# Dividing attention's sums on VectorE between two block transposes, and taking the last norm's statistics one tile at a time

**Profile.** How to read it: one execution, slowest core, us unless ns; L and a number is a source line. 1 busy time by engine, 2 the same in 40 slices (tenths; PEclk the granted TensorE clock), 3 DMA queues, 4 the chain that set the end, 5 groups by cost and what they waited for, 6 DMA issues and landing times.

```text
span 1415.3 us, 24170 instructions
## 1 busy us (share of the span) xinstructions
PE 1360.5 (96%) x8372; PEld 1088.1 (77%) x8372; DVE 783.5 (55%) x2037; ACT 629.9 (45%) x1182; POOL 516.7 (37%) x485
## 2 busy tenths in 40 slices
PE   8999999999999999999999999999988999999994
PEld 6888888888888888888887778777766887776662
DVE  5787765333333333333466666665676586666662
ACT  4444441111111111111138777777787233777772
POOL 4554542202020202021336554445435112565662
PEclk9999999999999999999999999999999999999997
DMA  6000011001010101010100000000011834465553
GB/s 253 1 0 0 0 66 69 6 40 45 1 45 1 44 0 44 0 45 0 49 27 21 2 20 20 20 20 3 6 46 44 328 120 153 83 109 97 105 98 45
DMA packets 20535, 73.43 MB, mean 52 GB/s; under 512 B 2320, under 2 KB 3344, under 8 KB 18000
## 3 DMA queue, kind: packets, MB, share of 16 engines
q0 software_dynamic: 10176, 25.17, 9.1%
q1 hardware_dynamic: 10256, 46.93, 9.1%
HBM read 52.95 MB, written 19.14 MB: 51 GB/s over the span
## 4 chain that ended last, share of the span: by engine, by line
PE 84%; DVE 6%; ACT 3%; issue 2%; DMA 2%; POOL 1%; DVEq 0%; POOLq 0%; ACTq 0%
PE ps L768 21%; PE ps L770 20%; PE ps L769 20%; PE ps L1016 5%; PE ps L1218 5%; PE ps L1008 2%; PE ps L1040 2%; DVE den L1665 2%; DMA h_rows<-hd 1%; PE ps L1125 1%; ACT cols L1448 1%; ACT cols L1436 1%; PE ps L1188 1%; PE ps L1034 1%; PE ps L1054 1%
## 5 line engine op out<-in xcount | busy, mean ns | idle before, releaser
L768 PE MATMUL ps<-feat,wsplit 128*128 128x512 f32 (+1 forms) x672 | 247.2, 368 | 3.2 <-PE ps L770 2.1
L770 PE MATMUL ps<-feat,wsplit 128*128 128x512 f32 (+1 forms) x672 | 244.5, 364 | 0.0
L769 PE MATMUL ps<-feat,wsplit 128*128 128x512 f32 (+1 forms) x672 | 244.3, 364 | 0.0
L1300 ACT ACTIVATE sg<-ps 128x512 f32<-128x512 f32 x64 | 38.3, 598 | 369.6 <-PE ps L770 369.6
L1585 DVE TENSOR_TENSOR m_f<-ps,sg 128x512 f32<-128x512 f32 x64 | 44.2, 691 | 245.8 <-ACT sg L1300 245.8
L1850 DVE CUSTOM_DVE_ANT_0 cols<-ps,msk 128x256 f32<-128x256 f32 (+1 forms) x512 | 148.9, 353 | 54.1 <-PE ps L1008 33.7
L527 POOL CAST wsplit<-wraw 128x3072 fp32r<-128x3072 f32 x9 | 24.8, 2752 | 399.4 <-PEq L956 387.1
L768 PEld LDWEIGHTS ps<-feat,wsplit 128*128 128x128 f32 x672 | 126.6, 188 | 26.3 <-issue 6.6
L1436 ACT COPY cols<-ps 128x512 f32<-128x512 f32 x192 | 112.1, 585 | 76.7 <-PE ps L1016 76.6
L770 PEld LDWEIGHTS ps<-feat,wsplit 128*128 128x128 f32 x672 | 126.6, 188 | 20.1
L769 PEld LDWEIGHTS ps<-feat,wsplit 128*128 128x128 f32 x672 | 126.7, 188 | 19.7
(11 more groups left out here) (285 smaller groups left out, 3051.7 us busy)
## 6 DMA issues: line engine op xcount, KB each, us to landing
wraw<-weights SPq DMA_DIRECT2D x11, 1536.0 KB, 6.4
rawx<-weights SPq DMA_DIRECT2D x8, 1536.0 KB, 13.3
ctx_raw<-ctx_t SPq DMA_DIRECT2D x8, 512.0 KB, 4.6
h_rows<-hd POOLq DMA_DIRECT2D x16, 256.0 KB, 4.2
out<-acc SPq DMA_DIRECT2D x4, 1024.0 KB, 5.2
qkv_raw<-weights SPq DMA_DIRECT2D x6, 512.0 KB, 7.3
acc<-x SPq DMA_DIRECT2D x1, 3072.0 KB, 17.8
acc<-x SPq DMA_DIRECT2D x2, 512.0 KB, 6.9
```

The costliest lines, as they stand in the source:

```text
L768: nc.tensor.matmul(out_, w_hi, m_hi, start=first, stop=False)
L769: nc.tensor.matmul(out_, w_lo, m_hi, start=False, stop=False)
L770: return nc.tensor.matmul(out_, w_hi, m_lo, start=False, stop=last)
```

**Timings so far.**

- time, median of 3 runs: 1418.67 us (1416.2 to 1424.42)
- the profiled execution: 1417.02 us, span 1415.3 us
- mean granted TensorE clock: 0.992 of full speed
- PE busy: 1360.5 us, 96% of the span
- DVE busy: 783.5 us, 55%
- ACT busy: 629.9 us, 45%
- POOL busy: 516.7 us, 37%
- chain that ended last, by engine: PE 84%, DVE 6%, ACT 3%, issue 2%, DMA 2%, POOL 1%

**Reference program.**

```python
# 32 heads of 16 features in 8 groups: 4 heads of q share one head of k and v
scores = jnp.einsum('bnghd,bmgd->bnghm', q, k) / scale
scores = jnp.where(causal, jnp.where(pad, NEG_INF, scores), NEG_INF)
attn = jax.nn.softmax(scores, axis=-1)
out = jnp.einsum('bnghm,bmgd->bnghd', attn, v).reshape(B, S, D)
x = x + out @ w_o.T + b_o
# then _layernorm(x) over the 512 features goes to the router and the experts
```

**Patch.** DVE reads the sums straight from PSUM with a transpose of each 32 by 32 block, takes the reciprocals of the row sums, multiplies, and after the second half of a tile transposes the blocks back into the feature-major tile that POOL splits. PE's pieces n0 to n3, oT0 and oT1 and ACT's copies go, and with them their turns in the PSUM banks; the order of heads in the rows of the output weights is changed on the host to match. DVE does its reads at units 7, 11, 15 and 23. The statistics of the last norm go tile by tile: 8 tiles in the last batch but one, 6 in the last, 2 at the start of the experts; POOL makes the scales of the first two groups inside the last batch.

```diff
-TURNED = {1: "hT0", 2: "hT1", 10: "oT1", 18: "oT0"}
-SUMMED = {0: "n2", 3: "kT", 6: "v", 8: "n3", 11: "qT0", 12: "n0", 14: "wo1", 16: "n1", 19: "qT1", 22: "wo0"}
+TURNED = {1: "hT0", 2: "hT1"}
+SUMMED = {3: "kT", 6: "v", 11: "qT0", 14: "wo1", 19: "qT1", 22: "wo0"}
+HEADS_READ = {7: (-1, 3), 11: (0, 0), 15: (0, 1), 23: (0, 2)}
+STATS_AT = {BATCH - 2: {1: 0, 3: 1, 5: 2, 9: 3, 13: 4, 17: 5, 19: 6, 21: 7}, BATCH - 1: {1: 8, 3: 9, 5: 10, 9: 11, 13: 12, 19: 13}}
...
                 if s != 3 and s != 5:
-                    after(pe, c["o_raw"], 4 * b + (0, 1, 2, 2, 3)[s])
+                    after(pe, c["o_blk"], 4 * b + (0, 1, 2, 2, 3)[s])
...
-            def turn_o(b, t, bank):
-            def turn_back(b, n):
...
-            def copy_out(b, n):
...
             def heads_read(b, n):
                 t, two = n // 2, n % 2
-                dve.wait_ge(c["n_ps"], 4 * b + n + 1)
-                o32 = ps[:, 7, :].rearrange("p (i j d) -> p i j d", i=4, j=4)
-                r = rden[:, :].rearrange("p (i j o) -> p i j o", i=4, j=4)
-                nc.vector.reciprocal(r, o32[:, :, :, HD:HD + 1]).then_inc(c["rden"], 1)
+                dve.wait_ge(c["O"], SETS * b + GROUP_ENDS[n] + 1)
+                nc.vector.transpose(o_blk[:, :], ps[:, 6, :]).then_inc(c["o_blk"], 1)
+                dve.wait_ge(c["o_blk"], 4 * b + n + 1)
+                o32 = o_blk[:, :].rearrange("p (i d) -> p i d", d=2 * HD)
+                r = rden[:, :].rearrange("p (i o) -> p i o", o=1)
+                nc.vector.reciprocal(r, o32[:, :, HD:HD + 1]).then_inc(c["rden"], 1)
                 dve.wait_ge(c["rden"], 4 * b + n + 1)
...
-                nc.vector.tensor_tensor(dst, o32[:, :, :, 0:HD], r.broadcast_to([P, 4, 4, HD]), ALU.mult).then_inc(sum_read, 1)
+                dst = o_div[:, :].rearrange("p (i d) -> p i d", d=2 * HD)[:, :, two * HD:(two + 1) * HD]
+                nc.vector.tensor_tensor(dst, o32[:, :, 0:HD], r.broadcast_to([P, 16, HD]), ALU.mult).then_inc(c["o_div"], 1)
+                if two:
+                    dve.wait_ge(c["o_div"], 4 * b + n + 1)
...
+                    nc.vector.transpose(o_rawT[:, :], o_div[:, :]).then_inc(c["o_rawT"], 1)
...
-            def stats_group(q):
-                for t in range(TPG):
-                    chd.mark(nc.vector.bn_stats(stats_d[:, t, :], acc[:, TPG * q + t, :]))
-                chd.wait(chd.n)
-                for t in range(TPG):
-                    chd.mark(nc.vector.bn_aggr(mv_d[:, TPG * q + t, :], stats_d[:, t, :]))
-                chd.wait(chd.n)
-                dve.sem_inc(d["stats"], 1)
+            def stats_tile(t):
+                chd.link(nc.vector.bn_stats(stats_d[:, t % TPG, :], acc[:, t, :]))
+                chd.link(nc.vector.bn_aggr(mv_d[:, t, :], stats_d[:, t % TPG, :]))
+                if t % TPG == TPG - 1:
+                    dve.sem_inc(d["stats"], 1)
```

More of the change, by code:

```diff
@@ L117, in batch_of @@
         return LAST if int(name[1:]) < LAG else OWN
-    if name in ("n2", "n3", "oT1", "wo1"):
+    if name == "wo1":
         return LAST
-    return OWN if name in ("n0", "n1", "oT0", "wo0") else NEXT
+    return OWN if name == "wo0" else NEXT
 def turn_of(name, b):
@@ L313, in decoder_layer @@
         oT = at("oT", [P, TPB, 2, KB, P], F32R)
-        o_rawT = at("o_rawT", [P, D], F32)
+        place[0] += 4 * D
         bias = at("bias", [P, D], F32)
-        o_raw = at("o_raw", [P, 2, 512], F32)
+        o_blk = at("o_blk", [P, 512], F32)
+        o_div = at("o_div", [P, D], F32)
         hc = at("hc", [P, TPB, D], F32)
@@ L325, in decoder_layer @@
         region(raw1_at)
-        o_tok = at("o_tok", [P, TPB, D], F32)
+        o_rawT = at("o_rawT", [P, D], F32)
         cols = at("cols", [P, 2 * KB, BATCH * SEQ], F32, off=feat_at)
@@ L377, in decoder_layer @@
             kT_ps="batches with k^T in PSUM", v_ps="batches with v in PSUM", q_ps="halves of q^T in PSUM", first="the first batch's k, v and q in SBUF",
-            oT_ps="tiles of o transposed in PSUM", oT_hi="the last one's hi", oT="tiles of o transposed and split", wo_ps="tiles of the output projection in PSUM",
+            o_rawT="tiles of o, feature-major", oT_hi="the last one's hi", oT="tiles of o split", wo_ps="tiles of the output projection in PSUM",
             S="sets with scores in PSUM", mx="units with masked scores and their maximum", sub="units less their maximum", P="units of probabilities",
             PT_ps="units transposed in PSUM", O="sets summed over v",
-            o_raw="heads' sums copied out", n_ps="heads' sums transposed back", rden="their reciprocal row sums",
+            o_blk="heads' sums transposed by blocks", rden="their reciprocal row sums", o_div="heads' sums divided",
             pool="GpSimd's own small steps", dve="the vector engine's")
@@ L648, in oT_split @@
             def oT_split(b, t):
-                k, n = turn_of(f"oT{t}", b + t)
-                pool.wait_ge(turned[k], n + 1)
+                pool.wait_ge(c["o_rawT"], TPB * b + t + 1)
                 after(pool, c["wo_ps"], TPB * (b - 1) + t + 1)
@@ L667, in add_bias, with rstd_d @@
                     nc.gpsimd.tensor_tensor(out=acc[:, TPB * b + t, :], in0=acc[:, TPB * b + t, :], in1=bias[:, :], op=ALU.add).then_inc(c["biased"], 1)
+            ch = Chain(pool, d["pool"])
+            def rstd_d(q):
+                pool.wait_ge(d["stats"], q + 1)
+                t = slice(q * TPG, (q + 1) * TPG)
+                ch.link(nc.gpsimd.tensor_scalar(ln_d[:, t, 0:1], mv_d[:, t, 1:2], 1.0, LN_EPS, ALU.mult, ALU.add))
+                ch.link(nc.gpsimd.tensor_tensor(out=ln_d[:, t, 1:2], in0=ln_d[:, t, 0:1],
+                                                in1=half_neg[:, 0:TPG].rearrange("p (t o) -> p t o", o=1), op=ALU.pow))
+                pool.sem_inc(d["rstd"], 1)
             rstd_c(0)
@@ L693, in _ @@
                 if b + 1 == BATCH:
+                    for q in range(2):
+                        rstd_d(q)
                     split(0, SLOT_MOE // 2, base)
                 oT_split(b, 0)
[L696 to L704, removed]
             def store_h(t):
@@ L708, in store_h @@
                 pool.dma_start(h_rows[t * P:(t + 1) * P, :], hd[:, t % 2, :]).then_inc(h_stored[t % 2], 16)
-            for q in range(GROUPS - 1):
-                rstd_d(q)
+            rstd_d(2)
             for t in range(9):
@@ L1073, in turned_piece @@
                     turn_h(of, int(name[2]), ps[:, 4 + k, :])
-                elif name[0] == "o":
-                    turn_o(of, int(name[2]), ps[:, 4 + k, :])
                 else:
@@ L1083, in summed_piece @@
                     pe.sem_inc(sum_read, 1)
-                elif name[0] == "n":
-                    turn_back(of, int(name[1]))
                 elif name == "kT":
@@ L1235, in slots @@
                 mm.then_inc(d["inv"], 1)
-            summed_piece("n2", BATCH)
             turned_piece("p0", BATCH)
@@ L1250, in _ @@
             up_d(0)
-            for name in ("kT", "v", "n3"):
+            for name in ("kT", "v", "qT0"):
                 summed_piece(name, BATCH)
@@ L1259, in _ @@
                     up_d(1)
-                    turned_unit(BATCH - 1, UNITS - 1)
-                    turned_unit(BATCH - 1, UNITS - 2)
-                    turn_o(BATCH - 1, 1, ps[:, 5, :])
                     down_d(0)
-                    for name in ("qT0", "n0", "wo1"):
-                        summed_piece(name, BATCH)
+                    summed_piece("wo1", BATCH)
                     head_t(AHEAD)
@@ L1426, in turned_read @@
                     nc.scalar.copy(h_rawT[:, t, :], bank).then_inc(turned[k], 1)
[L1427 to L1431, removed]
                 else:
@@ L1449, in exps @@
                 ins.then_inc(c["P"], 1)
-            def copy_out(b, n):
-                act.wait_ge(c["O"], SETS * b + GROUP_ENDS[n] + 1)
-                after(act, c["n_ps"], 4 * b + n - 1)
-                nc.scalar.copy(o_raw[:, n % 2, :], ps[:, 6, :]).then_inc(c["o_raw"], 1)
             def hT_hi_d(g):
@@ L1472, in pass_c @@
                         exps(b - 1, UNITS - 2 + u)
[L1473 to L1476, removed]
                     if u in TURNED:
@@ L1543, in _ @@
             hT_hi_d(3)
-            copy_out(BATCH - 1, 3)
             silu_d(0)
@@ L1551, in _ @@
                     silu_d(1)
-                    act.wait_ge(c["oT_ps"], TPB * BATCH)
-                    nc.scalar.copy(oT[:, 1, 0, :, :], ps[:, 5, :].rearrange("p (k n) -> p k n", k=KB)).then_inc(c["oT_hi"], 1)
+                    act.wait_ge(c["o_rawT"], TPB * BATCH)
+                    nc.scalar.copy(oT[:, 1, 0, :, :], o_rawT[:, :].rearrange("p (k n) -> p k n", k=KB)).then_inc(c["oT_hi"], 1)
                     hT_hi_d(AHEAD)
@@ L1808, in heads_read @@
                 t, two = n // 2, n % 2
-                dve.wait_ge(c["n_ps"], 4 * b + n + 1)
-                o32 = ps[:, 7, :].rearrange("p (i j d) -> p i j d", i=4, j=4)
-                r = rden[:, :].rearrange("p (i j o) -> p i j o", i=4, j=4)
```

(36 more changed lines are left out.)

**Estimate beforehand.** PE was taken to pace attention, busy 44.06 of a batch's 44.6 us. Seven batches' 22 us plus the last batch's 8 made 30 us, so 1389 us, 2.1% faster; range 1379 to 1402 us.

**After the run.** The kernel needs nearly the same time, 0.37% less.

The kernel takes 1416.12 us (median of 20 runs, 1408.67 to 1420.14), the one before 1420.96 us (20 runs, 1416.2 to 1425.79). The ratio is 0.9963, 95% interval 0.9948 to 0.9978: faster by 0.4%, where 2.1% was forecast. The profiled execution has a span of 1414.8 us. The two profiled executions lie closer together than the medians (1414.8 and 1415.3 us of span), as the one of the kernel before, 1417.02 us, is among its faster ones.

The account below looks back on a forecast made before the run.

Parts of the forecast that it names:

- a small saving: Attention, DVE: the division now reads SBUF, taking a little off the about 4 us more per batch.
- stays off the path: Attention: DVE, at 32 us of a batch of 41, does not hold up the chain of waits.
- the start of the experts was held to stay equal: Start of the experts: PE saves 1 us, DVE adds 1 us ahead of it, so the time stays about equal.
- expected to get 8 us shorter: Last attention batch, 40.7 us: 5 us back from statistics tile by tile, besides 3 from the transposes.
- the groups of statistics: Last attention batch: they delay the maxima, 2.40 us for their first halves alone; tile by tile gives 5 us back.
- 3.2 us were counted: Each attention batch: PE work saved, from a range of 3.0 to 3.6 us; 22 us over seven batches.
- the piece n2 at the border: Batch's border, where ACT's exponentials and copies pace PE: removing this 0.59 us PE piece gives back little.
- the feared 3 us: DVE in attention: block transposes of 3 us or more add 18 us per batch, about 1435 us; slower had chance 0.06.

Follow-up runs that it names:

- the divisions alone: The changed kernel with the last norm's statistics in groups and GpSimd's scales behind its other work, as in the kernel before: 1418.45 us, ratio 0.9974.

**Why the prediction was wrong.**

The forecast was 1389 us, 30 us faster; measured were 1416.1 us, 4.8 us faster. Its mechanism, that PE paces attention and loses 24 transposes a batch, held in the six batches in the middle.

**The main cause: the divided sums moved from PSUM to SBUF, and DVE's multiply then waits for GpSimd.** The prediction took the move as a small saving and said that DVE's added work "stays off the path". In the changed kernel the multiply takes 0.43 us in the median, and once in the first and once in the last batch 5.49 and 5.75 us, ending 0.28 and 0.29 us after a subtraction of 128 by 3072 that GpSimd was running. The maxima queue behind it on DVE, PE waits for them up to 5.3 us, and its clock falls (0.61 over the 8 us behind the multiply of the last batch): eight score matmuls then take 2.09 us in place of 1.07. With only the reciprocals moved to PSUM all 32 multiplies take 0.42 us and the kernel 1407.8 us; with GpSimd's subtractions cut in six the longest takes 1.52 us and the kernel 1405.6 us. So this is worth 7 to 10 us of the missing 27.

**The second cause: the start of the experts was held to stay equal, and the clock was not in the sum.** Up to the ninth tile's logits it did stay equal: the lead over the kernel before went from 7.9 to 7.2 us. There PE waits for DVE's read of the logits, and DVE, in its order, for two stores of rows one after the other. The two took 16.6 us in place of 15.5, PE's wait 2.25 us in place of 1.20, and PE resumed at 0.57 of its clock over the next 12 us (1.00 before); a second fall (0.66 in 1190 to 1195 us) followed, and by the end of the span the lead was 0.5 us. With the reciprocals in PSUM the gap was 2.14 us and the clock fell to 0.55; with 20 transposes that nothing reads put in that gap it stayed at 1.00, and the kernel went from 1407.8 to 1400.35 us: 7.5 us.

In part this loss seems to go with the execution and not with the change. The kernel before with nothing but its statistics changed also had a gap there, of 1.54 us, and its clock fell; with the divisions alone the clock stayed at 1.00 after 1.94 us. The changed kernel's 20 runs split: 1408.67 to 1410.66 us in the three whose mean clock was 0.987 to 0.990, 1415.02 to 1420.14 us in the seventeen at 0.981 to 0.985. So does the kernel before, in the 22 runs taken beside the experiments: 1417.87 to 1420.83 us in fourteen at 0.990 to 0.993, 1421.06 to 1427.08 us in eight at 0.986 to 0.989. The faster groups lie 8.6 us apart in their medians and the slower ones 7.7, where all runs together give 4.8. Each kernel was traced in one execution, and in the changed kernel itself no run filled the gap, so that this gap is what splits the runs, and why the changed kernel is so often in the slower group, stays open.

**The last batch was expected to get 8 us shorter, and got 3.7 us longer** (44.4 against 40.7 us). The step that failed is that the groups of statistics were taken for the only thing that holds it. That batch has no keys, values and queries to make, so DVE sets the pace of its first half: with the reciprocals in PSUM and no long multiply left, the first 19.7 us have DVE busy for 17.9 and PE for 13.6. There the reads of the sums, 1.4 to 2.1 us each, and four tiles of statistics stand ahead of the maxima. Without the multiply's wait the batch took 38.1 us, 2.6 less than before. With the divisions alone it took 44.3 us although no multiply in it was longer than 0.92 us: DVE was busy for 35.8 of them, with two groups of statistics in the chain. The statistics tile by tile are no gain by themselves: put alone into the kernel before they made it 5.7 us slower (1425.4 us). In its traced execution the last batch's first o reached GpSimd 2.8 us later, two of GpSimd's scales stood ahead of the next, and the clock fell in the experts; how the 5.7 us divide was not tested. The divisions alone took 1418.45 us, and whether the two together are faster than that is not shown: the intervals of the two ratios overlap.

**The gain of an ordinary batch was mis-sized: 3.2 us were counted, 2.5 were measured** (44.66 to 42.19 us). The prediction added up the steps of the chain, 0.59 and 0.63 us each. That the piece n2 at the border gives little was right: the run of ACT's exponentials there is as long as before. The other five gave 0.5 us each. Where a set's scores, piece n0 and two units' transposes took 1.07 + 0.59 + 0.87 = 2.53 us in the chain, the scores and the transposes now take 1.07 + 1.02 = 2.09: the units' transposes became 0.15 us longer when the piece ahead of them went. Over seven batches that is 5 us.

**What held:** a block transpose costs what a copy of that shape costs (0.71 against 0.69 us), so the feared 3 us did not come; six of them a batch do not make DVE the pacer of an ordinary batch (33.7 of 42.2 us).

What is left adds up: with the multiply freed and the gap filled the kernel takes 1400.35 us, 11 above the forecast. By the traces 5 of these are the seven batches' size and 5 the last batch (38.1 in place of 32.7).

**What to carry to other kernels.**

Before a DVE operation with two tensors is moved from PSUM to SBUF, look at what GpSimd runs at that time, by its longest instruction: a small operand kept in PSUM (here the reciprocals, 16 columns) or GpSimd's work in pieces took the wait away, for 7 to 10 us. A gap of PE in front of a wait that the change does not touch can cost more than its own length through the clock, and in some executions only; so lay the times of several runs beside their mean clock, and lay the granted clock of before and after beside each other behind every wait that got longer. Work moved to an earlier place in an engine's queue delays all that stood there, as the two scales of GpSimd did.

**What the runs showed of the hardware that was not expected.**

- A DVE multiply of 128 by 256 with a second operand of 16 columns in SBUF took 5.75 us against 0.43, held until 0.29 us after the end of GpSimd's instruction; with the 16 columns in PSUM none of 32 took over 0.423 us. The reciprocal just ahead of it, with one operand in SBUF, took 0.25 us while GpSimd ran.
- 20 transposes that nothing reads, 2.2 us of work in an idle gap, made a kernel 7.5 us faster, by keeping TensorE's clock at 1.00 where it had been 0.55 for 15 us.
- At the same point of six kernels the clock fell after gaps of 1.54, 1.71, 2.14 and 2.25 us, and stayed at 1.00 after 1.20 and 1.94 us: one trace per kernel, and no length that parts them.
- The gap there was in all six the time of two stores of rows (15.5 to 16.6 us) less 14.3 us.
